# One-hots made in pairs, samples stored two by two, and TensorE given blank products first: a recommendation tower on one core

## The diff under test

- VectorE writes the ids minus 1 beside the ids, and makes the one-hots of two neighbouring chunks in one instruction of 128 x 1024; ScalarE makes the last two chunks of every table, also as one Square and one Relu of 128 x 1024 (24 chunks in place of 18).
- `et` holds pairs of samples innermost: a feature of two samples lies in 8 neighbouring bytes. The dots read a sample's features at a stride of 8 bytes, and the copies write pairs.
- TensorE begins with ten products 128 x 128 by 128 x 512 of a tile that VectorE has cleared.
- The second table is loaded and split in two pieces. `z` lies in two buffers of `raw` (the dense part is loaded after the eleventh table has been used). The last block has six diagonal products (four samples in one product) in place of five.

```diff
-PIECES = [[(0, 2), (2, 4), (4, CHUNKS[t])] if t == 0 else [(0, CHUNKS[t])] for t in range(NS)]
+PIECES = [[(0, 2), (2, 4), (4, CHUNKS[t])] if t == 0 else [(0, 4), (4, CHUNKS[t])] if t == 1 else [(0, CHUNKS[t])]
+          for t in range(NS)]
+WARM = 10
...
-AT = [[4 * (g - g % 4) + (g - s) % 4 * 4 + s for g in range(LANES)] for s in range(QUADS)]
+AT = [[2 * (16 * (g // 8) + (g - s) % 4 * 4 + s) + g // 4 % 2 for g in range(LANES)] for s in range(QUADS)]
-DIAGONALS = 5
+DIAGONALS = 6
...
-        sids = sb("sids", [TP, RAWS, BATCH], I16)
+        sids = sb("sids", [TP, RAWS, 2, BATCH], I16)
+        blank = sb("blank", [P, BATCH], F32R)
+        z = raw[:, 1:3, :].rearrange("p t m -> p (t m)")[:, 0:BLOCKS * ZW].rearrange("p (c k) -> p c k", k=ZW)
-        et = sb("et", [P, BATCH, PITCH])
-        z = sb("z", [P, BLOCKS, ZW])
+        et = sb("et", [P, BATCH // 2, PITCH, 2])
...
+            sp.wait_ge(runs_used, RUNS_DONE[LAST - 1])
+            sp.dma_start(z[:, :, NPAIR:ZW], dense.rearrange("(p c) d -> p c d", c=BLOCKS)).then_inc(dense_in, 16)
...
-                nc.scalar.activation(et[:, COLS[t], SLOT[t]], look_up_bank(t), ACT.Copy
+                pairs = slice(COLS[t].start // 2, COLS[t].stop // 2)
+                nc.scalar.activation(et[:, pairs, SLOT[t], :], look_up_bank(t).rearrange("p (b two) -> p b two", two=2),
+                                     ACT.Copy
...
+            def squares(t):
+                act.wait_ge(shifted, t + 1)
+                if t:
+                    act.wait_ge(act_hot_made, t)
+                nc.scalar.activation(square[:, :, 0:WIDTH[t]], sids[:, t % RAWS, :, COLS[t]], ACT.Square,
+                                     bias=negrow[:, KINDS.index(CHUNKS[t]), CHUNKS[t] - 2:CHUNKS[t] - 1]
+                                     ).then_inc(squared, 1)
...
+                n = DONE[t] - 2
+                act.wait_ge(squared, t + 1)
+                if n >= HOTS:
+                    act.wait_ge(runs_used, RUN_OF[n + 1 - HOTS] + 1)
+                nc.scalar.activation(hot[:, n % HOTS:n % HOTS + 2, 0:WIDTH[t]], square[:, :, 0:WIDTH[t]], ACT.Relu,
+                                     bias=1.0, scale=-1.0).then_inc(act_hot_made, 1)
...
             split_high(0)
+            squares(0)
             one_hots(0)
             for t in range(LAST):
+                squares(t + 1)
                 split_high(t + 1)
                 one_hots(t + 1)
...
+            nc.vector.memset(blank[:, :].bitcast(F32), 0.0).then_inc(blank_made, 1)
...
+                nc.vector.tensor_scalar(sids[:, t % RAWS, 1, COLS[t]], sids[:, t % RAWS, 0, COLS[t]], 1.0, None,
+                                        ALU.subtract).then_inc(shifted, 1)
+                dve.wait_ge(shifted, t + 1)
+                for ch in range(0, CHUNKS[t], LO):
+                    if ch < CHUNKS[t] - 2:
+                        n = DONE[t] - CHUNKS[t] + ch
+                        if n >= HOTS:
+                            dve.wait_ge(runs_used, RUN_OF[n + 1 - HOTS] + 1)
+                        nc.vector.tensor_scalar(hot[:, n % HOTS:n % HOTS + 2, 0:WIDTH[t]], sids[:, t % RAWS, :, COLS[t]],
+                                                rowid[:, KINDS.index(CHUNKS[t]), ch:ch + 1], None,
+                                                ALU.is_equal).then_inc(hot_made, 1)
+                    dve.wait_ge(hi_made, HI_OF[t][ch])
+                    nc.vector.tensor_tensor(
+                        lo[:, t % SPLITS, ch * D:(ch + LO) * D], raw[:, t % RAWS, ch * D:(ch + LO) * D],
+                        hi[:, t % SPLITS, ch * D:(ch + LO) * D].bitcast(F32), ALU.subtract).then_inc(lo_made, 1)
...
-                            et[:, b, 0:ND], et[:, b, 1:NF], start=True, stop=True)
+                            et[:, b // 2, 0:ND, b % 2], et[:, b // 2, 1:NF, b % 2], start=True, stop=True)
...
+            pe.wait_ge(blank_made, 1)
+            for _ in range(WARM):
+                nc.tensor.matmul(tail[:, :], blank[:, 0:P], blank[:, :], start=True, stop=True)
             pe.wait_ge(consts, 2)
```

More of the change, by code:

```diff
@@ L49 @@
 DONE = [sum(CHUNKS[:t + 1]) for t in range(NS)]
-BYACT = [1, 2] * (NS // 2)
-ACT_HOTS = [sum(BYACT[:t]) for t in range(NS)]
-DVE_HOTS = [sum(CHUNKS[:t]) - ACT_HOTS[t] for t in range(NS)]
+PAIRS_DONE = [sum(CHUNKS[:t]) // 2 - t for t in range(NS)]
 LO = 2
-LOS = [[(a, min(a + LO, CHUNKS[t])) for a in range(0, CHUNKS[t], LO)] for t in range(NS)]
-LOS_DONE = [sum(len(los) for los in LOS[:t]) for t in range(NS)]
-LOWAT = [[min(a + 1, CHUNKS[t] - BYACT[t] - 1) for a, _ in LOS[t]] for t in range(NS)]
+LOS_DONE = [sum(CHUNKS[:t]) // LO for t in range(NS)]
 RAWS, SPLITS, HOTS, EBANKS = 4, 3, 16, 3
@@ L145, in group_views @@
             slots = GROUPS[c][g]
-            return (et[:, c * P:(c + 1) * P, slots[0]:slots[-1] + 1],
-                    emb[USE[c, g] % EBANKS][:, 0:len(slots) * P].rearrange("p (q b) -> p b q", b=P))
+            return (et[:, c * P // 2:(c + 1) * P // 2, slots[0]:slots[-1] + 1, :],
+                    emb[USE[c, g] % EBANKS][:, 0:len(slots) * P].rearrange("p (q b two) -> p b q two", b=P // 2, two=2))
         def look_up_bank(t):
@@ L170, in build @@
         filled, consts, rows_made = sem("filled"), sem("consts"), sem("rows_made")
-        gram_cleared, et_cleared = sem("gram_cleared"), sem("et_cleared")
+        gram_cleared, et_cleared, blank_made = sem("gram_cleared"), sem("et_cleared"), sem("blank_made")
         hi_made, lo_made = sem("hi_made"), sem("lo_made")
         hot_made, act_hot_made, runs_used = sem("hot_made"), sem("act_hot_made"), sem("runs_used")
-        squared, warmed = sem("squared"), sem("warmed")
+        squared, warmed, shifted = sem("squared"), sem("warmed"), sem("shifted")
         emb_full, emb_copied, emb_copied_dve = sem("emb_full"), sem("emb_copied"), sem("emb_copied_dve")
@@ L191, in _ @@
                     sp.wait_ge(runs_used, RUNS_DONE[t - RAWS])
-                sp.dma_start(sids[:, t % RAWS, :], small_ids[t, :].partition_broadcast(TP)).then_inc(sids_in[t], 16)
+                sp.dma_start(sids[:, t % RAWS, 0, :], small_ids[t, :].partition_broadcast(TP)).then_inc(sids_in[t], 16)
                 for n, (a, b) in enumerate(PIECES[t]):
@@ L197, in _ @@
                 if t == RAWS:
-                    sp.dma_start(z[:, :, NPAIR:ZW], dense.rearrange("(p c) d -> p c d", c=BLOCKS)).then_inc(dense_in, 16)
                     sp.dma_start(w1s[:, :, :], w1.rearrange("(n p) m -> p n m", p=P)).then_inc(w1_in, 16)
@@ L248, in copy_group @@
                 nc.scalar.activation(*group_views(c, g), ACT.Copy).then_inc(emb_copied, 1)
-            def one_hots(t):
[L252 to L268, removed]
+            def squares(t):
[5 more added lines that the diff above has]
+                                     ).then_inc(squared, 1)
+            def one_hots(t):
+                n = DONE[t] - 2
[4 more added lines that the diff above has]
+                                     bias=1.0, scale=-1.0).then_inc(act_hot_made, 1)
             def fold_first(c):
@@ L288, in _ @@
             nc.scalar.activation(square[:, 0, 0:1], negrow[:, 0, 0:1], ACT.Square).then_inc(warmed, 1)
+            act.wait_ge(warmed, 1)
             split_high(0)
+            squares(0)
             one_hots(0)
             for t in range(LAST):
+                squares(t + 1)
                 split_high(t + 1)
@@ L325, in _ @@
         def _(dve):
+            nc.vector.memset(blank[:, :].bitcast(F32), 0.0).then_inc(blank_made, 1)
             nc.vector.memset(gram[:, :, :], 0.0).then_inc(gram_cleared, 1)
-            nc.vector.memset(et[:, BATCH - P:BATCH, NF:PITCH], 0.0).then_inc(et_cleared, 1)
+            nc.vector.memset(et[:, (BATCH - P) // 2:BATCH // 2, NF:PITCH, :], 0.0).then_inc(et_cleared, 1)
             dve.wait_ge(rows_made, 2 * len(KINDS))
@@ L412, in look_up_run @@
                 for ch in range(a, b):
-                    act_ch = ch - (CHUNKS[t] - BYACT[t])
-                    if act_ch < 0:
-                        pe.wait_ge(hot_made, DVE_HOTS[t] + ch + 1)
+                    if ch < CHUNKS[t] - 2:
+                        pe.wait_ge(hot_made, PAIRS_DONE[t] + ch // 2 + 1)
                     else:
-                        pe.wait_ge(act_hot_made, ACT_HOTS[t] + act_ch + 1)
+                        pe.wait_ge(act_hot_made, t + 1)
                     nc.tensor.matmul(bank, hi[:, t % SPLITS, ch * D:(ch + 1) * D],
@@ L451, in diagonal_dots @@
                         gram[:, g // 16, g % 16 * ND:(g % 16 + QUADS) * ND],
-                        et[:, b:b + QUADS, :].rearrange("p b f -> p (b f)"), et[:, b:b + QUADS, 1:NF],
+                        et[:, b // 2:b // 2 + QUADS, :, b % 2].rearrange("p b f -> p (b f)"),
+                        et[:, b // 2:b // 2 + QUADS, 1:NF, b % 2],
                         start=True, stop=True)
```

## What the kernel has to compute

```python
e = jnp.stack([tbl_0[ids[:, 0]], ..., tbl_26[ids[:, 26]]], axis=1)   # 512 x 27 x 128
z = pairs j > i of einsum('bnd,bmd->bnm', e, e)                      # 512 x 351
h = concatenate([z, dense_ctx], axis=1)                              # 512 x 367
h = maximum(h @ W_top1 + b_top1, 0)                                  # 512
h = maximum(h @ W_top2 + b_top2, 0)                                  # 256
y = h @ W_top3                                                       # 512 x 1
```

## Baseline

| what | value |
| --- | --- |
| median of 3 runs | 109.04 us (109.03 to 109.43) |
| the profiled execution: its own time, its span | 109.91 us, 108.1 us |
| busy of the span: PE, PEld, DVE, ACT, POOL | 96.2, 78.7, 66.2, 62.4, 69.6 us |
| ACT in 5 to 60 us: idle for the tables' DMA; for PE | 5.5; 2.9 us |
| DVE in 20 to 51 us: busy | 29.65 of 31 us |
| ACT Square (x18), Relu (x18) of one chunk | mean 702 ns, mean 614 ns |
| DVE `lo` of two chunks (x52) | mean 415 ns |
| PE from 6.17 to 57.77 us | the lookups of 11 tables (188 products) and 7 groups of transposes |

### One profiled run, no edit

The page is one execution under the profiler, slowest core; times in us unless marked ns, Lnnn a source line. Parts: engine busy times, 40 slices in busy tenths (PEclk is TensorE's granted clock), DMA queues, the critical chain, the costliest instruction groups (busy, mean ns, idle before and its releaser), DMA issues.

```text
span 108.1 us, 3434 instructions
## 1 busy us (share of the span) xinstructions
PE 96.2 (89%) x1451; PEld 78.7 (73%) x1451; DVE 66.2 (61%) x174; ACT 62.4 (58%) x102; POOL 69.6 (64%) x73
## 2 busy tenths in 40 slices
PE   0079999999889999999999995999999799898992
PEld 0047678678668887886888884888898689797890
DVE  5098889999979989999999104402630073206302
ACT  5084999997998999999496036122522061503230
POOL 7787777787877778877877777777777760000000
PEclk9999999999999999999999999999999999999999
DMA  1788879998777678850112222121221211000000
GB/s 27 228 245 291 329 171 333 352 352 278 264 109 285 147 251 311 198 197 24 49 30 58 56 62 55 53 56 49 55 71 50 55 49 30 6 6 3 6 0 1
DMA packets 7746, 14.03 MB, mean 130 GB/s; under 512 B 2529, under 2 KB 4833, under 8 KB 7730
## 3 DMA queue, kind: packets, MB, share of 16 engines
q1 hardware_dynamic: 5778, 9.80, 29.0%
q0 software_dynamic: 1952, 4.00, 12.7%
HBM read 13.79 MB, written 0.00 MB: 128 GB/s over the span
## 4 chain that ended last, share of the span: by engine, by line
PE 58%; DMA 11%; DVE 10%; ACT 7%; issue 6%; SPq 6%; ACTq 0%; DVEq 0%
PE gram L463 11%; DMA raw<-in_small 11%; PE hid L490 11%; PE emb L418 8%; PE emb L423 8%; DVE hot L342 5%; PE tail L505 4%; PE emb L434 4%; PE hid L505 3%; DVE lo L336 3%; ACT hi L238 2%; PE emb L477 2%; PE tail L513 2%; PE hid L418 2%; PE hid L423 2%
## 5 line engine op out<-in xcount | busy, mean ns | idle before, releaser
L227 POOL DMA_INDIRECT got<-in_tbl,idx x61 | 67.7, 1110 | 18.5 <-issue 18.5
L342 DVE TENSOR_SCALAR hot<-sids,rowid 128x512 fp32r<-128x512 int16 (+1 forms) x86 | 37.4, 471 | 2.7 <-DMA sids<-in_small_ids 2.7
L418 PE MATMUL emb<-hot,hi 128*128 128x512 f32 x94 | 29.3, 422 | 7.3 <-ACT hi L238 6.2
L418 PEld LDWEIGHTS emb<-hot,hi 128*128 128x128 f32 x94 | 17.8, 198 | 13.6 <-issue 6.1
L423 PE MATMUL emb<-hot,lo 128*128 128x512 f32 x94 | 26.7, 402 | 0.0
L336 DVE TENSOR_TENSOR lo<-raw,hi 128x256 fp32r<-128x256 f32 x52 | 21.1, 415 | 2.9 <-ACT hi L238 2.9
L423 PEld LDWEIGHTS emb<-hot,lo 128*128 128x128 f32 x94 | 18.2, 194 | 3.9
L367 DVE STREAM_TRANSPOSE raw<-gram 128x416 f32<-128x416 f32 x8 | 4.5, 595 | 22.7 <-PE gram L463 22.7
L238 ACT ACTIVATE hi<-raw 128x1024 fp32r<-128x1024 f32 (+3 forms) x14 | 14.2, 1014 | 5.5 <-DMA raw<-in_small 5.5
L278 ACT ACTIVATE square<-hid,b1s 128x128 f32<-128x128 f32 x16 | 5.0, 364 | 17.2 <-PE hid L490 17.2
L463 PE MATMUL gram<-et 128*26 128x26 f32 x984 | 12.9, 191 | 1.9 <-DVE raw L367 1.1
(11 more groups left out here) (34 smaller groups left out, 47.9 us busy)
## 6 DMA issues: line engine op xcount, KB each, us to landing
raw<-in_small SPq DMA_DIRECT2D x7, 512.0 KB, 6.7
raw<-in_small SPq DMA_DIRECT2D x4, 640.0 KB, 6.1
sids<-in_small_ids SPq DMA_DIRECT2D x12, 128.0 KB, 4.8
got<-in_tbl,idx POOLq DMA_INDIRECT x61, 4.5
w1s<-in_w SPq DMA_DIRECT2D x1, 768.0 KB, 7.9
w2s<-in_w SPq DMA_DIRECT2D x1, 512.0 KB, 9.1
raw<-in_small SPq DMA_DIRECT2D x2, 128.0 KB, 3.9
raw<-in_small SPq DMA_DIRECT2D x1, 256.0 KB, 4.1
```

What stands on the lines that cost most here:

```text
L227: pool.indirect_dma_start(got[:, sum(GATHERED[:c]) + q, :], None, tables[ORDER[q]][:, :], bass.IndirectOffsetOnAxis(idx[:, c, ORDER[q]:ORD ...
L342: nc.vector.tensor_scalar(hot[:, n % HOTS, 0:WIDTH[t]], sids[:, t % RAWS, COLS[t]], rowid[:, KINDS.index(CHUNKS[t]), ch:ch + 1], None, ALU ...
L418: nc.tensor.matmul(bank, hi[:, t % SPLITS, ch * D:(ch + 1) * D], hot[:, (DONE[t] - CHUNKS[t] + ch) % HOTS, 0:WIDTH[t]], start=(ch == 0), s ...
```

## Measured

Slower: a run takes 9.5% more time than it did.

The changed kernel takes 119.51 us (median of 4 runs, 118.81 to 120.3) beside 109.24 us before: a ratio of 1.095, 95% interval 1.085 to 1.105. The profiled execution of it took 120.3 us with a span of 118.5 us, 10.4 us more than the 108.1 of before. The prediction was 106.9 us.

What follows compares the result with a forecast made beforehand. The prediction took ScalarE and VectorE together to bound the kernel up to 58 us, and gathers to limit the gain at the end. It summed 109.0 - 2.3 + 0.2 = 106.9 us, between 105.8 and 108.4.

Steps and rivals of the forecast that it cites:

- Together TensorE should leave the tables about 3 us earlier: Tables: the expected changes on ScalarE, VectorE and TensorE together let TensorE finish them about 3 us earlier.
- the twelve shifts: VectorE, tables: writing the ids minus 1 adds twelve instructions of 0.3 us each.
- The lookup's copy: ScalarE: writing pairs takes about 0.6 us in place of 1.13; 11 copies give back some 5.5 us.
- The pairs of one-hots: VectorE, tables: 78 equalities become some 39 paired ones at an estimated 0.7 us.
- VectorE was to save 3 to 4 us: VectorE, tables: paired equalities, with the added shifts counted, take 3 to 4 us less.
- about 0.4: VectorE, tables: each of the 78 single equalities before the change takes about 0.4 us from start to start.
- ScalarE's six more one-hots: ScalarE, tables: six more one-hots, partly made up by longer instructions, cost 2 to 3 us.
- The ten blank products: TensorE's start: they move the slow stretch ahead of the data, worth 1 to 2 us, partly eaten by the shift.
- The sixth diagonal product: TensorE: it adds 0.27 us in exchange for 0.1 us of small products.
- The way to the other side: Dots: if the 8-byte stride slows 984 small products by a third, about 4 us more, ending near 110.5 us.
- faster: Whole kernel: chance 0.83 of a shorter time, beside 0.08 for within half a per cent and 0.09 for slower.
- The limit by the gathers: GpSimd, end: gathers keep their pace, last issued at 87.95 us; at most 2.1 us passes through, 2.4 if they quicken.

## Looking back

### Why the prediction was wrong

**The main cause.** The changed kernel is slower by 10.3 us (119.51 beside 109.24) because the pairing ties VectorE's and ScalarE's lists into a ring. ScalarE's Square of a table now needs the shifted ids, which VectorE writes only after its last difference of the table before; `hi` stands behind that Square; and VectorE's differences need `hi`. So each engine stands about 1.4 to 1.6 us per table for the other: 15.7 us of waiting on either side in the profile after, beside 2.9 us for VectorE and none for this Square before. With nothing but the shift (the ids minus 1) moved one table ahead, which opens the ring, the same instructions took 109.06 us, a ratio to the kernel before of 0.996 (0.993 to 1.000), and the two waits fell to 3.0 and under 0.2 us. With nothing but such a ring put into the kernel before, that kernel took 123.18 us, a ratio of 1.126.

**The step that failed.** "Together TensorE should leave the tables about 3 us earlier" was a sum of shorter busy times on two full engines. It took the twelve shifts as 0.3 us of work each and as a delay ahead of the first one-hot. It did not ask where in VectorE's list a shift stands, and who waits for it, once for every table. The diff shows it: the shift is the first instruction of a table's loop, and `squares(t + 1)` stands ahead of `split_high(t + 1)`. TensorE instead reached the dots at 69.01 us in place of 59.19. The sum itself was near: with the ring open the dots began 1.4 to 2.9 us earlier than before (at 57.74, 56.56 and 56.20 us in three traced forms, beside 59.12 before). So what failed was the order, and not the costs.

**The terms.** The lookup's copy at "about 0.6" us was right: 616 ns in place of 1129. The Trainium skill ("SBUF — State Buffer", section "Door 1: The DMA port swizzle (why `[64,N]` ≈ `[32,N]`)") says that SBUF has lines of 16 bytes and that two accesses to a line are needed for full pace. The trace agrees with that rule: single words 128 bytes apart took 1129 ns, pairs of words 616, runs of four 582.

The pairs of one-hots "at an estimated 0.7" were right (743 ns from start to end, 0.67 us of the chain), and so were shifts of 0.3. VectorE was to save 3 to 4 us. By the prediction's own "about 0.4" for each of the 78 equalities the saving would be only 0.3 us (31.2 - 27.3 - 3.6); it comes to 3.5 from the 34.4 us that they were busy. With the ring open VectorE was busy for 62.4 us in place of 66.2, so the 3.8 us saved bear the figure out. ScalarE's six more one-hots, put at 2 to 3 us, took 3.5: its Squares and Relus were busy for 25.9 us in place of 22.4.

The ten blank products at TensorE's start, "worth 1 to 2 us", were worth 0.36 us at the end of the tables. With the ring opened by moving the shifts from the third table on one table ahead, the profiled executions with and without them stood 0.33 us apart at the second table and 0.36 us apart at the first dots. Without them the first products did go at half pace, but with them TensorE waited for VectorE's one-hots instead (0.80 us at 12.71 us). At the end no gain was left: the kernel took 109.74 us with them (107.69 to 111.69 in 12 executions) and 108.39 us without (108.12 to 110.11). In the run without them the granted clock read 1.00, the upper level of 2.4 GHz, from 5.5 to 12 us all the same, so that row doesn't show this pace.

The sixth diagonal product, put at 0.27 us, was right in size: 1.64 us for six in place of 1.33 for five.

**The way to the other side.** The danger that the prediction named was the dots' stride of 8 bytes. It costs nothing: 193 ns a product, 191 before, and 12.4 us busy in place of 12.9. The real danger, an order on two engines, was not on the list, and "faster" had a chance of 0.83.

**The limit by the gathers.** That GpSimd's gathers would let at most 2.1 to 2.4 us through was the right kind of limit, but "keep their own pace" was wrong. With `hi` put ahead of the Square, single gathers took up to 2.36 us, and the last was issued at 93.39 us in place of 87.95; the kernel took 113.16 us with VectorE's wait for `hi` down to 3.6. It isn't that VectorE paused too little: from 20 to 40 us it was busy for 18.93 of 20 us there, but for 19.19 before the change and for 18.62 with the shift moved one table ahead, where the last gather was issued at 87.47 us. In the change as made it was busy for 14.39, and the last gather was issued at 90.24. With the ring open and no blank products the last gather was issued at 88.79 us, TensorE stood 1.40 us for it, and the chain of waits ran through the gathers: of 2.6 us won at the tables, 1.0 us of span was left at the end. Leaving out the last three gathers as well gave 107.85 us, too close to 108.39 to settle how much the gathers hold back.

**What stays open.** With the ring open, the best form took 0.990 (0.986 to 0.994) of the time before, about 1 us of the 2.1 predicted. The forms with blank products took 0.996 and 0.999, though a profiled execution of one of them took 107.69 us, inside the predicted range. Why nine of the 12 executions of that form took 109.40 us and more was not found, and so it isn't shown that the blank products cost time. What makes the gathers' issue longer in one order of VectorE's list than in another was not found either.

### What to carry to other kernels

When a change moves a small result from one in-order engine to another, write both lists side by side and follow the waits round: if A waits for something late in B's list, and B for something behind that wait in A's, every pass pays the two in series, however short each instruction is. The cure is to issue the small result one pass ahead, in the right place for the first pass too. A sum of busy times on two engines is a forecast only once that circle has been ruled out.

### What the runs showed of the hardware

In the kernel before, TensorE's first products, after it had stood idle from the start, ran about 0.43 us apart for some 5 us (two end 0.85 us after the two before them, later ones 0.46) while the granted clock read 1.00; blank products ahead of them removed that and gave 0.36 us at the end of the tables.

GpSimd's issue of an indirect DMA took 0.94 us where VectorE was idle, up to 1.99 us beside single one-hots in the kernel before, and up to 2.36 us where VectorE ran paired one-hots and differences without a pause; two of the long ones ended 0.12 us after the end of a pair. The Trainium skill ("SBUF — State Buffer", section "Who interferes with whom") says that VectorE in its two-port modes and GpSimd share a port pair that one of them holds for a whole instruction while the other is blocked. These two rows agree with that rule; that the one-hots run in such a mode, no run here shows. How much it costs wasn't a matter of VectorE's busy share: at 18.93 of 20 us busy the issues took 1.20 us in the mean, at 18.62, with VectorE's list in another order, 1.10, and at 19.19, before the change, 1.11.
